# A graph network's edge scatter: the first 38 chunks laid edge by partition, their places read from on-chip memory

## The edit

The first 38 chunks, which are block 0, become two batches of 19. Their rows are loaded with edge e of a chunk on partition e, which is how the places of block 0 come out of VectorE, so the places are cast to integers where they lie and the scatters take their indices from there; block 0 is no longer stored to `place_list`. The two numbers of an edge are turned to this layout by two transposes on TensorE, and the attribute loads of these batches move from SyncE's queue to ScalarE's. SyncE's first issues are put in another order: the first fill comes ahead of the loads of the other blocks' numbers. The later batches are cut anew from chunk 38 on: up to chunk 97 they were 24, 24, 24 and 25 chunks, and are 19, 19, 19, 20 and 20.

```diff
...
-BATCHES, NEED = [], []
+
+HEAD = 2
+BATCHES, NEED = [(W0 // HEAD * i, W0 // HEAD) for i in range(HEAD)], []
+assert W0 % HEAD == 0 and W0 // HEAD <= L
 for _s in range(len(SUPERS)):
...
     home_0 = sb("home_0", [W0, 1])
+    dst_f = sb("dst_f", [W0, P])
+    first_ids = sb("first_ids", [P, 2, W0])
+    place_first = sb("place_first", [P, W0], u32)
     home_n = sb("home_n", [P, QB - 1])
...
     s_list = sem("place_list_written")
+    s_first = sem("first_places_as_integers")
+    s_dstf = sem("first_destinations_made")
+    s_idsT = sem("first_ids_turned")
+    s_ids = sem("first_ids_copied")
     s_xT = sem("x_turned")
...
     def batch_in(m):
-        return s_ea[m % 2], 16 * (3 * (m // 2) + (6 if m == NBATCH - 1 else 3))
+        return s_ea[m % 2], 16 * (1 if m < HEAD else 1 + 3 * (m // 2 - 1) + (6 if m == NBATCH - 1 else 3))
     def places_in(m):
-        return s_idx[m % RI], 16 * (m // RI + (2 if m == NBATCH - 1 else 1))
+        if m < HEAD:
+            return s_first, 1
+        return s_idx[m % RI], 16 * (m // RI + (2 if m == NBATCH - 1 else 1) - (1 if m % RI < HEAD else 0))
...
             j0, w = BLOCKS[q]
-            sp.wait_ge(s_pli, q + 1)
+            sp.wait_ge(s_pli, q)
             sp.dma_start(place_list[j0 * P:(j0 + w) * P].rearrange("(r c) -> r c", c=P), place_i[0:w, :]).then_inc(s_list, 16)
-            sp.wait_ge(s_list, 16 * (q + 1))
+            sp.wait_ge(s_list, 16 * q)
...
         sp.dma_start(dst_0[:, :], dst[0:e0].rearrange("(r c) -> r c", c=P)).then_inc(s_d0, 16)
-        load_batch(0)
...
-        sp.wait_ge(s_pad, 1)
-        for to, ids, in_sem in ((src_n, src, s_n1), (dst_n, dst, s_nd)):
+        def other_ids(to, ids, in_sem):
             sp.dma_start(to[:, 0:QB - 2, :], ids[e0:cut0].rearrange("(q r c) -> r q c", q=QB - 2, c=P)).then_inc(in_sem, 16)
...
             sp.dma_start(to[full:full + 1, QB - 2, 0:E - cut1], ids[cut1:E].rearrange("(r c) -> r c", r=1)).then_inc(in_sem, 16)
+
         sp.wait_ge(s_fill, 1)
         fill_group(0)
-        load_batch(1)
-        store_list(0)
-        load_places(0)
+        sp.wait_ge(s_pad, 1)
+        other_ids(src_n, src, s_n1)
+        other_ids(dst_n, dst, s_nd)
         fill_group(1)
...
         store_list(1)
-        load_places(1)
         for m in range(2, 4):
...
             for c in range(BATCHES[m][1]):
-                index = places_last[:, c:c + 1] if m == NBATCH - 1 else places[:, m % RI, c:c + 1]
+                if m < HEAD:
+                    at = BATCHES[m][0] + c
+                    index = place_first[:, at:at + 1]
+                else:
+                    index = places_last[:, c:c + 1] if m == NBATCH - 1 else places[:, m % RI, c:c + 1]
                 pool.indirect_dma_start(out=placed, in_=rows[:, m % RR, c, :], in_offset=None,
...
+        for m in range(HEAD):
+            c0, width = BATCHES[m]
+            act.dma_start(ea_in[:, m, 0:width, :], ea[c0 * P:(c0 + width) * P, :].rearrange("(c p) f -> p c f", p=P)).then_inc(s_ea[m], 16)
         act.wait_ge(s_one, 1)
...
             link(v.tensor_tensor(place_f[:, to], place_e[:, to], place_c[:, to], ALU.add))
-            if q:
-                dve.wait_ge(s_plT, q)
+            if q == 1:
+                dve.wait_ge(s_first, 1)
+            if q > 1:
+                dve.wait_ge(s_plT, q - 1)
             v.scalar_tensor_tensor(place_d[:, to], beyond[:, to], float(NROWS + j0 * P), place_f[:, to], ALU.add, ALU.min).then_inc(s_pl, 1)
...
             j0, w = BLOCKS[q]
-            dve.wait_ge(s_plT, q + 1)
-            if q:
-                dve.wait_ge(s_list, 16 * q)
+            dve.wait_ge(s_plT, q)
+            if q > 1:
+                dve.wait_ge(s_list, 16 * (q - 1))
             v.tensor_copy(place_i[0:w, :], ps_back[0:w, BACK:BACK + P]).then_inc(s_pli, 1)
...
             ids = rows[:, to, 0:w, :].bitcast(fp32)
-            v.tensor_copy(id_f[:, 0:w], src_in[:, r, 0:w])
-            v.tensor_scalar(ids[:, :, ID + 1:ID + 2].rearrange("p c a -> p (c a)"), dst_in[:, r, 0:w], float(SHIFT), None, ALU.add)
-            link(v.tensor_copy(part[0], ea_in[:, r, 0:w, :]))
-            mark(v.tensor_scalar(id_t[:, 0:w], id_f[:, 0:w], 1.0 / NB, -(NB - 1) / (2.0 * NB), ALU.mult, ALU.add))
-            link(v.tensor_tensor(ea_rest[:, 0:w, :], ea_in[:, r, 0:w, :], part[0], ALU.subtract))
-            v.tensor_scalar(ids[:, :, ID:ID + 1].rearrange("p c a -> p (c a)"), id_t[:, 0:w], BIG, BIG, ALU.add, ALU.subtract)
+            if m < HEAD:
+                c0 = BATCHES[m][0]
+                for side in range(2):
+                    v.tensor_copy(ids[:, :, ID + side:ID + side + 1].rearrange("p c a -> p (c a)"), first_ids[:, side, c0:c0 + w])
+                link(v.tensor_copy(part[0], ea_in[:, r, 0:w, :]))
+                link(v.tensor_tensor(ea_rest[:, 0:w, :], ea_in[:, r, 0:w, :], part[0], ALU.subtract))
+            else:
+                v.tensor_copy(id_f[:, 0:w], src_in[:, r, 0:w])
+                v.tensor_scalar(ids[:, :, ID + 1:ID + 2].rearrange("p c a -> p (c a)"), dst_in[:, r, 0:w], float(SHIFT), None, ALU.add)
+                link(v.tensor_copy(part[0], ea_in[:, r, 0:w, :]))
+                mark(v.tensor_scalar(id_t[:, 0:w], id_f[:, 0:w], 1.0 / NB, -(NB - 1) / (2.0 * NB), ALU.mult, ALU.add))
+                link(v.tensor_tensor(ea_rest[:, 0:w, :], ea_in[:, r, 0:w, :], part[0], ALU.subtract))
+                v.tensor_scalar(ids[:, :, ID:ID + 1].rearrange("p c a -> p (c a)"), id_t[:, 0:w], BIG, BIG, ALU.add, ALU.subtract)
             link(v.tensor_copy(part[1], ea_rest[:, 0:w, :]))
...
         homes(dst_0[:, 0:1], home_0[:, :], home_b0[:, :].rearrange("r (q b) -> r q b", q=1), 1)
+        v.tensor_scalar(dst_f[:, :], dst_0[:, :], float(SHIFT), None, ALU.add).then_inc(s_dstf, 1)
         v.tensor_scalar(tri[:, :], row_no[:, :], col_no[:, 0:1], None, ALU.is_gt)
...
         v.tensor_scalar(beyond[:, :], row_no[:, :], float(P), col_no[:, 0:1], ALU.mult, ALU.add)
+        dve.wait_ge(s_idsT, 1)
+        v.tensor_copy(first_ids[:, :, :], ps_back[:, 0:2 * W0].rearrange("p (s c) -> p s c", s=2)).then_inc(s_ids, 1)
+        dve.wait_ge(s_ids, 1)
         build_rows(0)
         place(0)
-        integers(0)
+        dve.wait_ge(s_pl, 1)
+        v.tensor_copy(place_first[:, :], place_d[:, 0:W0]).then_inc(s_first, 1)
         buckets(1)
...
             ranks(0, m)
+        pe.wait_ge(s_dstf, 1)
+        nc.tensor.transpose(ps_back[:, 0:W0], node_t[0:W0, :], ident[0:W0, 0:W0])
+        nc.tensor.transpose(ps_back[:, W0:2 * W0], dst_f[:, :], ident[0:W0, 0:W0]).then_inc(s_idsT, 1)
         pe.wait_ge(s_sel, 2)
         add_bases(0)
-        block_back(0)
         turn_buckets(1)
...
         pe.wait_ge(s_picked, 1)
-        pe.wait_ge(s_pli, 1)
+        pe.wait_ge(s_ids, 1)
         for m in range(7):
...
         pe.wait_ge(s_tabr, NTAB)
-        pe.wait_ge(s_pli, 2)
+        pe.wait_ge(s_pli, 1)
         for q in range(2, QB):
...
                 block_back(q - 1)
-                pe.wait_ge(s_pli, q)
+                pe.wait_ge(s_pli, q - 1)
             ranks(q, 6)
...
         pe.wait_ge(s_picked, QB)
-        pe.wait_ge(s_pli, QB)
+        pe.wait_ge(s_pli, QB - 1)
         pe.wait_ge(s_Cw, 1)
...
```

## The program it belongs to

```python
def flow(x, edge_index, edge_attr, Wf1, bf1, Wf2, bf2, Wn1, bn1, Wn2, bn2):
    past, future = edge_index
    fwd = concat([x[future], x[past], edge_attr], axis=1)
    bwd = concat([x[past], x[future], edge_attr], axis=1)
    out = mlp(concat([fwd, bwd]), Wf1, bf1, Wf2, bf2)
    total = segment_sum(out, concat([future, past]), 3125)
    return mlp(total, Wn1, bn1, Wn2, bn2)

def sage(x, W, b, src, dst):
    mean = segment_sum(x[src], dst, 3125) / max(count(dst), 1)[:, None]
    return relu(concat([x, mean], axis=1) @ W + b)

# x (3125, 32), src and dst (103125,) with dst sorted, edge_attr (103125, 16)
x = layernorm(x + flow(x, [src, dst], edge_attr, ...))
x = layernorm(x + sage(x, W, b, src, dst))
```

## The kernel as it stood

| | |
|---|---|
| median of 3 runs | 1213.09 us (1211.43 to 1213.33) |
| profiled execution, its own time | 1217.43 us |
| its span | 1214.5 us |
| PE / DVE / ACT / POOL busy | 84% / 74% / 57% / 65% of the span |
| mean granted TensorE clock | 0.896 of full speed |
| scatters (POOL, L557) | 772.1 us busy |

### One profiled run, no edit

One profiled execution on the slowest core, in us unless ns is written; L12 is line 12 of the kernel. 1 busy time (PEld: TensorE's weight loads), 2 busy tenths in 40 slices (PEclk: granted clock), 3 DMA queues, 4 the chain that ended last, 5 costly groups with the idle time before them and its releaser, 6 DMA issues.

```text
span 1214.5 us, 44536 instructions
## 1 busy us (share of the span) xinstructions
PE 1020.6 (84%) x18353; PEld 955.9 (79%) x18353; DVE 898.7 (74%) x3262; ACT 688.7 (57%) x1289; POOL 784.6 (65%) x817
## 2 busy tenths in 40 slices
PE   4684727999967996799999999987899998898896
PEld 3573527999967996799999999987898988895455
DVE  8678877888865785588787888876887888775514
ACT  2530005777755674577777777765677777773110
POOL 2777777777777777777777777777777777500000
PEclk9657557999987997899999999999899999997696
DMA  5571102213211321222312312140222111105170
GB/s 192 160 256 25 31 17 77 67 43 95 75 37 50 87 57 34 71 63 66 76 45 58 104 44 57 34 130 22 48 46 39 35 30 30 34 8 236 47 232 16
DMA packets 145305, 87.27 MB, mean 72 GB/s; under 512 B 79588, under 2 KB 142283, under 8 KB 144712
## 3 DMA queue, kind: packets, MB, share of 16 engines
q1 hardware_dynamic: 117996, 70.54, 20.0%
q0 software_dynamic: 25792, 13.26, 4.8%
q10 hardware_dynamic: 1308, 0.55, 0.2%
HBM read 39.93 MB, written 44.33 MB: 69 GB/s over the span
## 4 chain that ended last, share of the span: by engine, by line
POOL 51%; PE 20%; issue 18%; DVE 6%; ACT 2%; SPq 1%; DMA 1%; POOLq 0%; ACTq 0%; DVEq 0%
POOL placed L557 51%; PE bank L1352 3%; PE bank L1253 3%; PE bank L1257 3%; PE bank L1255 3%; PE bank L1282 1%; PE bank L1234 1%; DVE hot L961 1%; PE bank L1288 1%; ACT hid L658 1%; DVE hid L974 1%; DVE bank L969 1%; PE bank L1336 1%; PE bank L1327 1%; SPq L470 1%
## 5 line engine op out<-in xcount | busy, mean ns | idle before, releaser
L557 POOL DMA_INDIRECT placed<-rows,places x797 | 772.1, 969 | 261.7 <-issue 242.7
L961 DVE TENSOR_SCALAR hot<-number,tile 128x128 bf16<-128x128 uint16 x1800 | 345.5, 271 | 35.8 <-DMA tile<-placed 35.8
L1253 PE MATMUL bank<-V,hotT 128*128 128x128 bf16 x2700 | 301.2, 221 | 0.0
L1255 PE MATMUL bank<-U,hotT 128*128 128x128 bf16 x2700 | 300.7, 221 | 0.0
L1257 PE MATMUL bank<-Cw,rowT 128*128 128x128 bf16 x2700 | 300.4, 221 | 0.0
L969 DVE SCALAR_TENSOR_TENSOR bank<-bank,hid 128x512 f32<-128x512 f32 (+2 forms) x234 | 160.7, 687 | 147.8 <-ACT hid L658 142.8
L648 ACT ACTIVATE hotT<-bank 128x1024 bf16<-128x1024 bf16 (+2 forms) x234 | 230.7, 986 | 42.3 <-PE bank L1234 41.6
L664 ACT ACTIVATE hid<-bank 128x512 bf16<-128x512 f32 (+2 forms) x234 | 135.9, 581 | 174.1 <-DVE bank L969 171.8
L658 ACT ACTIVATE hid<-bank 128x512 bf16<-128x512 f32 (+2 forms) x234 | 137.4, 587 | 99.8 <-PE bank L1257 94.2
L1253 PEld LDWEIGHTS bank<-V,hotT 128*128 128x128 bf16 x2700 | 191.9, 99 | 0.7
L1255 PEld LDWEIGHTS bank<-U,hotT 128*128 128x128 bf16 x2700 | 191.2, 99 | 0.0
(11 more groups left out here) (210 smaller groups left out, 999.3 us busy)
## 6 DMA issues: line engine op xcount, KB each, us to landing
placed<-fill SPq DMA_DIRECT2D x9, 1600.0 KB, 12.6
tile<-placed SPq DMA_DIRECT2D x220, 64.0 KB
placed<-rows,places POOLq DMA_INDIRECT x797
blocks_out<-A SPq DMA_DIRECT2D x20, 490.0 KB
A<-blocks_out SPq DMA_DIRECT2D x4, 2450.0 KB, 13.4
blocks_out<-A SPq DMA_DIRECT2D x10, 540.0 KB
A<-blocks_out SPq DMA_DIRECT2D x2, 2700.0 KB, 14.2
ea_in<-in_edge_attr_dram SPq DMA_DIRECT2D x19, 184.0 KB
```

Source lines behind the costliest of these rows:

```text
L557: pool.indirect_dma_start(out=placed, in_=rows[:, m % RR, c, :], in_offset=None, out_offset=bass.IndirectOffsetOnAxis(ap=index, axis=0)).t ...
L961: ins = v.tensor_scalar(hot[:, k % RH, side, c, :], number[:, at:at + P], who, None, ALU.is_equal)
L1253: nc.tensor.matmul(to, hotT[:, k % 2, c * P:(c + 1) * P], V[:, j, t, :], start=c == 0 and t == 0, stop=False)
L1255: nc.tensor.matmul(to, hotT[:, k % 2, (n + c) * P:(n + c + 1) * P], U[:, i, t, :], start=False, stop=False)
```

## Forecast, written ahead of the run

The prediction took GpSimd's serial scatters to set the order until 845 us. With the head start lost at batch 3, it summed 1213.1 + 2 (cut) + 3 (ScalarE's queue) - 1 (narrower batches) = 1217 us, range 1210 to 1223.

## On the chip

Run time stayed within half a per cent, up by 0.17%.

The changed kernel takes 1215.76 us (median of 20 runs, 1212.72 to 1217.65) against 1213.40 us before (20 runs, 1211.43 to 1215.72): a ratio of 1.0017, with a 95% interval of 1.0010 to 1.0024, or 2.1 us slower (the two medians lie 2.4 us apart). The prediction was 1217 us, slower, in a range of 1210 to 1223 us. Being 0.17% slower, the outcome falls under "within 0.2%", to which the prediction gave a chance of 0.25, and not under "slower", which had 0.55.

A forecast was written before the change was run, and what follows sets the result against it.

The forecast's parts named there:

- The end moves with the scatters, one to one.: GpSimd sets the order until 845 us, a scatter every 1.26 us; moving the scatters moves the end by as much.
- Without the list the first scatter starts near 17.5 us.: At the start, without the places' round trip through memory: first scatter near 17.5 us instead of 26.9, 9 us of gain.
- The cut leaves 57 chunks, GpSimd runs dry at about 90 us and waits 11 us, and batch 3 begins at 101.1 us.: Batches 0 to 2 hold 57 chunks, formerly 72; GpSimd waits 11 us for batch 3, built in VectorE's later loop.
- Before, chunk 57 started at 99.2 us, so the cut loses 2 us.: At batch 3: chunk 57 moves from 99.2 us to 101.1 us, so the gain is gone and about 2 us lost.
- the prediction's term of 1 us for narrower batches: In the sum: about 1 us back because the batches are narrower.
- ScalarE's queue is held up by the loads of 64-byte pieces, 5 us a load by the tile loads' rate, 3 us of it likely.: In the prologue: first edge-row loads may make ScalarE 5 us late, and batch 3 too; 3 us taken as likely.

The follow-up runs named there:

- the second trace of the change: The change as it is, run once more beside another kernel on the same chip: ratio 1.0016 (1.0005 to 1.0027) against the kernel before.

## Review

### Why the prediction was right, and where its sum was not

The main cause of the outcome is that GpSimd, which scatters the edge rows one chunk after another and so sets the end, ran out of built batches: it started 9.1 us sooner, at 17.8 us where it was 26.9, and then stood idle for 11.1 us in front of batch 3, whose rows VectorE builds only after it has helped to make tables of node products. The scatters behind can go no sooner than that batch, and it came no sooner, so the kernel is 2.1 us slower (3.2 us by the mean span from first to last instruction) and not 9 us faster. Shown: with batch 3 built ahead of the tables, and batch 4 loaded and built one turn earlier to match, the wait was gone and the kernel took 0.9935 of the time before; with nothing but batch 2 widened from 19 to 26 chunks (and the next two narrowed), the wait fell to 2.1 us and the ratio was 0.9925.

Point by point, as the prediction had it:

- *The end moves with the scatters, one to one.* Right, to about 2 us. Over seven runs of six changed kernels the start of chunk 72, just behind the waits, moved from 8.0 us sooner than before to 1.6 us later, and the time from 9.1 us less to 2.1 us more, within 1.8 us of each other throughout. The tile phase idles 36 to 38 us at its gates for tiles, so it can use such a lead. How the last 2 us of loss reach the end is not shown: at the last scatter the two traces of the change are 0.4 us later and 0.3 us sooner than the trace of before, itself of a long execution.
- *Without the list the first scatter starts near 17.5 us.* Right: 17.8 us.
- *The cut leaves 57 chunks, GpSimd runs dry at about 90 us and waits 11 us, and batch 3 begins at 101.1 us.* Right: the last scatter ahead of the wait ends at 90.2 us, the wait is 11.08 us, chunk 57 starts at 101.26 us.
- *Before, chunk 57 started at 99.2 us, so the cut loses 2 us.* Mis-sized. It started at 100.42 us: the scatter at 119.35 us was taken for chunk 73 and is chunk 72. And a waiting GpSimd starts 0.3 us after the rows are ready, not 0.8 us. The cut alone, put into the kernel before, cost nothing (ratio 0.9991, interval 0.9981 to 1.0001; 0.1 us more by mean span). In its trace batch 3 is ready 0.76 us sooner, as the prediction's term of 1 us for narrower batches has it.
- *ScalarE's queue is held up by the loads of 64-byte pieces, 5 us a load by the tile loads' rate, 3 us of it likely.* Wrong. Both loads, 4864 pieces, were issued in 2.00 us, 0.4 ns a piece. The prediction took 2 ns from seven tile loads of 512 pieces; one of the seven has 128, which makes it 2.2 ns and changes nothing. The copy behind the two loads came at 6.07 us instead of 5.91 (6.26 to 6.65 us in the other five traces), after a wait for VectorE and not for its queue. The Trainium skill ("DMA: Bandwidth & Descriptors", section "Anatomy of one DMA — SWDGE (gpsimd) path") says that many descriptors can be emitted before their incremental cost shows up; it says so of GpSimd's path, and this trace shows the like of ScalarE's.
- *Not in the sum at all: SyncE issues the first fill ahead of the other blocks' numbers.* VectorE waited 1.85 and 2.79 us for them. With the old order put back alone, and the 64-byte pieces left as they were, these waits were gone, chunk 57 came 3.8 us forward and the ratio went from 1.0017 to 0.9970, so this is where the 2.1 us come from, and more; it takes the place of the 3 us given to ScalarE's queue. Part of it was hidden in the traces by ScalarE's twelve weight loads, issued in 6 us where they took 9.5.

So the forecast was right by its main mechanism, that the 9 us of head start are lost to a wait of 11 us. The small remainder was luck: the sum had 2 + 3 - 1 = 4 us and 2.1 us were measured, but the cut's 2 us weren't there, ScalarE's 3 us weren't either, and a delay on SyncE's queue that the sum didn't have stood in for them. What stays open: why those weight loads issue faster, and why the change is 5.7 us behind the old order of loads by the times (about 1.5 us of uncertainty either way) but 3.8 us by chunk 57, or 4.6 us with the second trace of the change.

### What to carry to other kernels

When a serial engine is let start sooner, count what is ready for it then: its head start lasts only to the first batch that is made by somebody else's clock, and changing the batch sizes moves that point. A load that is put first for one engine is late for another, and which of the two matters depends on where the wait ends last: here the same swap was worth 5.7 us one way while GpSimd starved (ratios 1.0017 and 0.9970), and 3.6 us the other way when it didn't (0.9935 and 0.9965, whose intervals just overlap; the traces have chunk 57 4.2 us later). A delay that shrinks between two traces may not be absorbed; look for a second difference that pays for it, and undo one of them.

### What the runs showed of the hardware

- The two loads of 2432 pieces of 64 bytes each took ScalarE's queue 2.00 us to issue (1.88 to 2.21 us over the six traces that have them). In the first 6 us of the changed kernel its transfers were

```profile
q10 hardware_dynamic: 4896, 0.31, 53.0%
```

(packets, MB, share of 16 engines), which is 0.53 x 16 x 6 us / 4896 = 10.4 ns a packet. The Trainium skill ("DMA: Bandwidth & Descriptors", section "Measured (HBM→SBUF, 128 partitions, SWDGE, issued from GpSimd)") gives about 10.5 ns a packet for its smallest transfers issued from GpSimd. That figure is a transfer's length over its 64 packets, and the one here a DMA engine's busy time per packet, so the likeness of the two isn't a confirmation.
- The issue of a small load held its queue for microseconds, and for how many went by what was issued ahead of it. The last of the three loads of source numbers, 0.3 KB, held SyncE for 5.54 us in the change, with the first fill ahead of it (5.53 to 5.80 us in three more traces). With the fill behind it and the 64-byte pieces still there it took 3.75 and 3.72 us, and in the two kernels without these pieces 3.57 and 2.38 us. So the longer issue goes with the fill, not with the small pieces.
- A scatter of 128 rows by indirect DMA takes GpSimd 0.96 us and the next starts 0.30 us later; with the slower ones among them the first 57 came at 1.29 us each, and this pace didn't depend on where the places came from: the first 57 took 73.6 us with all of them loaded from `place_list` (before) and 73.9 us with 38 of them from VectorE's own array (batch 3 ahead).
